# New stage orders for all engines of an eight-core graph network, fewer zero products in the fill, last MLP2 group in halves

### What does this kernel compute?

```python
x = _layernorm(x + _L0_gnn_ref(x, W, adj))          # masked attention, 4 heads of 32
x = _layernorm(x + _L1_gnn_ref(x, W, adj, bias))    # three weights: diagonal, upper, lower neighbours
x = _layernorm(x + _L2_gnn_ref(x, adj, W1, ...))    # A_hat @ x, 128->256, batchnorm, relu, 256->128, batchnorm
x = _layernorm(x + _L3_gnn_ref(x, adj, Wg0, ...))   # two graph layers, then LSTMs over windows of 1, 2, 3, 4
# in L2
agg = einsum('nm,bmd->bnd', A_hat, features)
h = relu(batchnorm(agg @ W1.T + b1, g1, be1))       # statistics over all 64 x 128 rows
out = batchnorm(h @ W2.T + b2, g2, be2)
```

### What was edited?

All tables are replaced: the turn, fill and drain tables of TensorE, ScalarE, VectorE and GpSimd, and the three of the tail. They hold the same stages with the same dependencies; the turn is cut at another place, so that the fill tables are shorter and the drain tables longer. The new orders were computed for a fill without most zero products, and with GpSimd's and VectorE's work placed apart from each other. `CLOCK_GAPS` goes from 6 + 4 + 5 + 5 + 5 = 25 zero products to 2 + 2 = 4. In MLP2 the last group is multiplied in two halves of 256 columns, the second into bank S1, with statistics of their own.

```diff
         CLOCK_DRAIN, CLOCK_BN = 2, 5
-        CLOCK_GAPS = {("scores", 0): (YB, 6), ("transpose", 0): (ZB, 4), ("anorm_t", 0): (ZB, 5),
-                      ("transpose", 3): (YB, 5), ("transpose", 5): (YB, 5)}
+        CLOCK_GAPS = {("scores", 0): (YB, 2), ("transpose", 0): (ZB, 2)}
...
         TURN_PE = (
-            ("attend", 1), ("neighbours", -3), ("aggregate", -5), ("scores", 4), ("scores", 5), ("transpose", 3),
-            ("queries", 2), ("attend", 2), ("keys", 2), ("scores", 6), ("aggregate", -4), ("attend", 3),
-            ("transpose", 4), ("mix", -5), ("aggregate", -3), ("scores", 7), ("hidden", -3), ("aggregate", -2),
-            ("mix", -4), ("attend", 4), ("transpose", 5), ("mix", -3), ("values", 2), ("mix", -2), ("transpose", 6))
+            ("attend", -2), ("transpose", -1), ("keys", 1), ("scores", 1), ("scores", 2), ("aggregate", -8),
+            ("attend", -1), ("transpose", 0), ("mix", -9), ("aggregate", -7), ("hidden", -4), ("attend", 0),
+            ("transpose", 1), ("mix", -8), ("aggregate", -6), ("mix", -7), ("scores", 3), ("values", 1),
+            ("attend", 1), ("transpose", 2), ("mix", -6), ("neighbours", -3), ("aggregate", -5), ("queries", 2),
+            ("scores", 4))
...
         FILL_PE = (
-            ("first_products", 0), ("keys", 0), ("queries", 0), ("scores", 0), ("values", 0), ("keys", 1), ("scores", 1), ("queries", 1),
-            ("transpose", 0), ("scores", 2), ("values", 1), ("attend", 0), ("transpose", 1), ("scores", 3),
-            ("anorm_t", 0), ("transpose", 2), ("queries", 2), ("keys", 2), ("attend", 1), ("transpose", 3),
+            ("queries", 0), ("first_products", 0), ("keys", 0), ("scores", 0), ("values", 0), ("scores", 1),
+            ("keys", 1), ("queries", 1), ("transpose", 0), ("scores", 2), ("values", 1), ("attend", 0),
+            ("transpose", 1), ("scores", 3), ("keys", 2), ("attend", 1), ("transpose", 2), ("queries", 2),
+            ("scores", 4), ("anorm_t", 0), ("attend", 2), ("transpose", 3), ("scores", 5), ("values", 2),
...
         TURN_POOL = (
-            ("x1_low_0", -2), ("x1_biased", -3), ("xt_high", 2), ("q_low", 1), ("x1_low_1", -2), ("first_sum", -1),
-            ("x2_rstd", -3), ("xt_low", 2), ("x1_rstd", -1), ("x1_apply", -1), ("v_third", 1))
+            ("x1_rstd", -2), ("x1_apply", -2), ("x1_low_0", -2), ("v_third", 0), ("x1_biased", -3), ("q_low", 1),
+            ("x1_low_1", -2), ("first_sum", -1), ("x2_rstd", -3), ("xt_high", 2), ("xt_low", 2))
...
         def second_layer_vector(dve):
             def turn(t):
...
                 need(dve, mlp_mm, g + 1)
+                if g == G - 1:
+                    dve.bn_stats(stats_slot(bn_stats2, G - 1), bank[g % BUFS_B][:, 0:T // 2]).then_inc(y2_stat, 1)
+                    need(dve, mlp_mm, G + 1)
+                    dve.bn_stats(stats_slot(bn_stats2, G), S1[:, T // 2:T]).then_inc(y2_stat, 1)
+                    return
...
         def second_layer_tensor(pe):
...
+                if g == G - 1:
+                    pe.wait_ge(wg_centred, 1)
+                    halves = (out[:, 0:T // 2], slice(0, T // 2)), (S1[:, T // 2:T], slice(T // 2, T))
+                else:
+                    halves = ((out, slice(0, T)),)
+                for to, cols in halves:
+                    for k in range(HID):
...
+                        mm = pe.matmul(to, w2t[:, k, :], hid[:, p, k, cols], start=(k == 0), stop=(k == HID - 1))
+                    mm.then_inc(mlp_mm, 1)
...
-                    need(pe, y2_stat, G - (G - 1 - i) % BUFS_B if i < BUFS_B else 0)
+                    need(pe, y2_stat, G - (G - 1 - i) % BUFS_B if i < BUFS_B else G + 1)
```

More of the change, by code:

```diff
@@ L138, in build @@
         bn_stats1 = sb("bn_stats1", [128, HID, EARLY * 6 + 3 + (G + 1 - EARLY) * 6])
[L139 removed]
+        bn_stats2 = sb("bn_stats2", [128, EARLY * 6 + 3 + (G + 1 - EARLY) * 6])
         bn_fin = sb("bn_fin", [128, 3, 6])
@@ L378, in build @@
-            ("q_full", 2), ("x1_high_1", -1), ("probs_high", 4), ("sums_out", -3), ("exp", 5), ("hidden_out_0", -3),
-            ("hidden_out_1", -3), ("exp", 6), ("probs_high", 5), ("sums_out", -2), ("x2_apply", -2))
+            ("hidden_out_1", -5), ("probs_high", -3), ("exp", -2), ("sums_out", -10), ("x2_apply", -4),
+            ("v_first", 0), ("probs_high", -2), ("exp", -1), ("agg_high", -4), ("sums_out", -9), ("q_high", 1),
+            ("v_second", 0), ("x1_high_0", -2), ("probs_high", -1), ("exp", 0), ("k_high", 1), ("sums_out", -8),
@@ L380, in build @@
+            ("q_full", 1), ("probs_high", 0), ("x1_high_1", -2), ("exp", 1), ("sums_out", -7), ("hidden_out_0", -4))
         TURN_DVE = (
[L381 to L384, removed]
@@ L385, in build @@
-            ("hidden_stats_0", -4), ("max", 3), ("v_left", 1), ("attention_scale", 1), ("probs_low", 2),
-            ("attention_out", 1))
+            ("attention_out", -3), ("agg_low", -4), ("max", 0), ("attention_scale", -2), ("attention_out", -2),
+            ("probs_low", -1), ("max", 1), ("attention_scale", -1), ("k_low", 1), ("attention_out", -1),
+            ("second_sum", -3), ("probs_low", 0), ("x2_stats", -3), ("x2_moments", -3), ("max", 2),
+            ("attention_scale", 0), ("x1_stats", -1), ("probs_low", 1), ("attention_out", 0), ("x1_moments", -1),
@@ L408, in build @@
[L408 to L412, removed]
@@ new lines, in build @@
+            ("row_bias", 0), ("attend", 4), ("transpose", 6), ("keys", 3), ("attend", 5), ("scores", 8),
+            ("transpose", 7), ("scores", 9), ("values", 3), ("attend", 6), ("transpose", 8), ("scores", 10),
+            ("aggregate", 0), ("scores", 11), ("attend", 7), ("transpose", 9), ("aggregate", 1), ("mix", 0),
+            ("attend", 8), ("aggregate", 2), ("queries", 4), ("transpose", 10), ("keys", 4), ("aggregate", 3),
+            ("attend", 9), ("mix", 1), ("scores", 12), ("transpose", 11), ("mix", 2), ("scores", 13), ("mix", 3),
@@ new lines, in build @@
+            ("attend", 10), ("transpose", 12), ("values", 4), ("scores", 14), ("aggregate", 4), ("attend", 11),
+            ("transpose", 13), ("aggregate", 5), ("mix", 4), ("scores", 15), ("mix", 5), ("aggregate", 6),
+            ("attend", 12), ("transpose", 14), ("queries", 5), ("scores", 16), ("scores", 17), ("neighbours", 0),
+            ("attend", 13), ("transpose", 15), ("mix", 6), ("scores", 18), ("aggregate", 7), ("scores", 19),
+            ("keys", 5), ("attend", 14), ("transpose", 16), ("mix", 7), ("aggregate", 8), ("hidden", 0),
@@ new lines, in build @@
+            ("aggregate", 9), ("attend", 15), ("transpose", 17), ("mix", 8), ("mix", 9), ("aggregate", 10),
+            ("attend", 16), ("transpose", 18), ("aggregate", 11), ("values", 5), ("mix", 10), ("attend", 17),
+            ("neighbours", 1), ("queries", 6), ("scores", 20))
+        FILL_ACT = (
+            ("first_high", 0), ("q_high", 0), ("weights_high", 0), ("k_high", 0), ("v_first", 0), ("exp", 0),
+            ("v_second", 0), ("q_high", 1), ("probs_high", 0), ("exp", 1), ("k_high", 1), ("v_first", 1),
+            ("probs_high", 1), ("exp", 2), ("k_high", 2), ("probs_high", 2), ("q_high", 2), ("exp", 3),
+            ("q_full", 2), ("v_second", 1), ("probs_high", 3), ("exp", 4), ("v_first", 2), ("probs_high", 4),
+            ("exp", 5), ("v_second", 2), ("q_high", 3), ("probs_high", 5), ("exp", 6), ("exp", 7), ("probs_high", 6),
+            ("k_high", 3), ("q_full", 3), ("x1_high_0", 0), ("probs_high", 7), ("exp", 8), ("x1_high_1", 0),
+            ("probs_high", 8), ("exp", 9), ("sums_out", 0), ("v_first", 3), ("probs_high", 9), ("sums_out", 1),
+            ("exp", 10), ("v_second", 3), ("sums_out", 2), ("q_high", 4), ("probs_high", 10), ("exp", 11),
+            ("k_high", 4), ("sums_out", 3), ("q_full", 4), ("probs_high", 11), ("exp", 12), ("x1_high_0", 1),
+            ("x1_high_1", 1), ("probs_high", 12), ("exp", 13), ("sums_out", 4), ("v_first", 4), ("probs_high", 13),
+            ("sums_out", 5), ("exp", 14), ("x2_apply", 0), ("probs_high", 14), ("sums_out", 6), ("exp", 15),
+            ("agg_high", 0), ("v_second", 4), ("exp", 16), ("probs_high", 15), ("sums_out", 7), ("q_high", 5),
+            ("x1_high_0", 2), ("k_high", 5), ("q_full", 5), ("x1_high_1", 2), ("probs_high", 16), ("sums_out", 8),
+            ("exp", 17), ("hidden_out_0", 0), ("sums_out", 9))
@@ new lines, in build @@
+        FILL_DVE = (
+            ("q_low", 0), ("mask", 0), ("first_low", 0), ("degrees", 0), ("max", 0), ("v_left", 0), ("max", 1),
+            ("weights_low", 0), ("q_low", 1), ("probs_low", 0), ("max", 2), ("attention_scale", 0),
+            ("scale_adjacency", 0), ("attention_out", 0), ("probs_low", 1), ("v_left", 1), ("attention_scale", 1),
+            ("max", 3), ("attention_out", 1), ("probs_low", 2), ("max", 4), ("attention_scale", 2), ("anorm_t", 0),
+            ("attention_out", 2), ("k_low", 2), ("probs_low", 3), ("max", 5), ("attention_scale", 3), ("v_left", 2),
```

(96 more changed lines are left out.)

92 lines of the change are left out of this document (5 added, 87 removed), and 73 rows, old and new, of tables (DRAIN_ACT, DRAIN_DVE, DRAIN_POOL, FILL_POOL).

### What does the profiler show before the change?

The page is one execution under the profiler, slowest core; times in us unless marked ns, Lnnn a source line. Parts: engine busy times, 40 slices in busy tenths (PEclk is TensorE's granted clock), DMA queues, the critical chain, the costliest instruction groups (busy, mean ns, idle before and its releaser), DMA issues.

```text
span 349.8 us, 9627 instructions; the slowest of 8 cores (347.7 to 349.8 us)
## 1 busy us (share of the span) xinstructions
PE 338.4 (97%) x2844; PEld 295.5 (84%) x2844; DVE 300.3 (86%) x1445; ACT 301.6 (86%) x765; POOL 242.9 (69%) x388
## 2 busy tenths in 40 slices
PE   8999989999999999999999999999999998999994
PEld 4787989999998999999999999999764658679994
DVE  4889989989999999999999999988696896357766
ACT  3779989999999999999999999996769964778774
POOL 8496979989888988889888887889632334600133
PEclk9999999999999999999999999999999999999999
DMA  3167664445363464735636245100006000000001
GB/s 98 45 168 175 161 160 122 115 128 123 107 167 91 124 145 109 171 82 132 145 108 169 72 119 136 48 2 2 1 2 240 0 2 0 1 2 1 2 0 62
DMA packets 18469, 30.93 MB, mean 88 GB/s; under 512 B 3825, under 2 KB 5234, under 8 KB 18290
## 3 DMA queue, kind: packets, MB, share of 16 engines
q1 hardware_dynamic: 18274, 30.12, 33.7%
q10 hardware_dynamic: 144, 0.20, 0.2%
HBM read 11.43 MB, written 0.52 MB: 34 GB/s over the span
## 4 chain that ended last, share of the span: by engine, by line
PE 86%; ACT 5%; DVE 5%; issue 2%; POOL 1%; POOLq 0%; DVEq 0%; ACTq 0%
PE bank L1315 20%; PE bank L1342 11%; PE bank L1356 8%; PE bank L1438 7%; PE bank L956 7%; PE bank L1392 4%; PE bank L1496 4%; PE bank L972 4%; PE bank L101 3%; PE bank L739 3%; PE bank L1377 3%; PE bank L735 3%; PE bank L1374 2%; PE bank L1427 2%; ACT work_b L685 1%
## 5 line engine op out<-in xcount | busy, mean ns | idle before, releaser
L1612 ACT ACTIVATE work_a<-work_a 128x128 f32<-128x128 f32 x256 | 82.0, 400 | 2.2 <-DVE work_a L1805 2.1
L1805 DVE CUSTOM_DVE_ANT_0 work_a<-bank,mask 128x128 f32<-128x128 f32 x256 | 58.9, 286 | 1.3 <-issue 1.2
L1342 PE MATMUL bank<-w_l,work_a 128*128 128x128 f32 x384 | 52.9, 275 | 0.3 <-ACT work_a L1572 0.3
L1342 PEld LDWEIGHTS bank<-w_l,work_a 128*128 128x128 f32 x384 | 48.8, 191 | 0.9 <-ACT work_a L1572 0.6
L1717 DVE SCALAR_TENSOR_TENSOR probs_lo<-bank,probs_hi 128x512 f16<-128x512 f32 x64 | 43.4, 677 | 1.9 <-ACT probs_hi L1566 1.8
L1566 ACT ACTIVATE probs_hi<-bank 128x512 f16<-128x512 f32 x64 | 38.7, 605 | 2.6 <-PE bank L1356 1.4
L1356 PE MATMUL bank<-ident,work_a 128*128 128x128 f32 x256 | 39.5, 277 | 0.4 <-DVE probs_lo L1717 0.3
L1438 PE MATMUL bank<-k_head,q_pairs 128*128 128x256 f32 x224 | 35.2, 286 | 1.0 <-issue 1.0
L1922 POOL TENSOR_TENSOR work_a<-work_a,neg_half_wide 128x4 f32<-128x4 f32 (+1 forms) x34 | 33.2, 977 | 2.7
L1572 ACT COPY work_a<-bank 128x384 f32<-128x384 f32 x64 | 30.7, 483 | 4.2 <-PE bank L1315 3.8
L1438 PEld LDWEIGHTS bank<-k_head,q_pairs 128*128 128x128 f32 x224 | 31.6, 189 | 2.3 <-issue 1.4
(11 more groups left out here) (228 smaller groups left out, 1053.1 us busy)
## 6 DMA issues: line engine op xcount, KB each, us to landing
q_pairs<-q_parts SPq DMA_DIRECT2D x56, 128.0 KB, 2.3
k_head<-k_parts SPq DMA_DIRECT2D x56, 128.0 KB, 2.4
work_a<-in_xt SPq DMA_DIRECT2D x16, 256.0 KB, 3.5
work_a<-in_x SPq DMA_DIRECT2D x16, 256.0 KB, 3.8
k_head<-k_parts SPq DMA_DIRECT2D x56, 64.0 KB, 2.0
lstm_w<-in_lstm_w SPq DMA_DIRECT2D x1, 2048.0 KB, 9.2
out<-fin SPq DMA_DIRECT2D x2, 192.0 KB, 1.9
wqkv<-in_wqkv ACTq DMA_DIRECT2D x1, 192.0 KB, 4.1
```

The lines of the kernel that those rows point to most:

```text
L1342: mm = pe.matmul(z_bank(y)[:, b * D:(b + 1) * D], agg3[:, b % 2, k * N:(k + 1) * N], w_l1[:, k, :], start=(k == 0), stop=(k == 2))
L1612: e = act.activation(scores[:, b % 2, cols], scores[:, b % 2, cols], ACT.Exp, bias=neg_max[:, b % 2, h:h + 1], scale=-1.0)
L1805: op = dve.tensor_tensor_reduce(scores[:, b % 2, cols], (S0, S1)[b % 2][:, cols], mask[:], -1.0, 3.0e38, ALU.add, ALU.min, neg_max[:, b % ...
```

### How fast was the old version?

| | before |
|---|---|
| median time of 3 runs (lowest to highest) | 350.87 us (350.36 to 351.64) |
| the profiled execution's own time | 351.61 us |
| its span, slowest core | 349.8 us |
| spans of the 8 cores | 347.7 to 349.8 us |
| busy: TensorE, weight loads | 338.4 us (97%), 295.5 us (84%) |
| busy: ScalarE, VectorE, GpSimd | 301.6 us (86%), 300.3 us (86%), 242.9 us (69%) |
| share of the chain that ended last: TensorE, ScalarE, VectorE, issue | 86%, 5%, 5%, 2% |

### Faster or slower?

Run time went down by 1.2%.

The kernel after takes 346.98 us (346.77 to 347.61), the kernel before beside it 351.25 us: ratio 0.9878, 95% interval 0.9855 to 0.9901. That is 4.3 us faster. The profiled execution took 346.77 us, its slowest core's span is 345.1 us (343.3 to 345.1 us over the cores).

What follows compares the result with a forecast made beforehand. The prediction took TensorE to bound the kernel where the change acts, with ScalarE and VectorE close behind. From 350.9 us it subtracted 2.0 (fill) and 0.1 (MLP2) to get 348.8 us, between 346.2 and 351.9.

Steps and rivals of the forecast that it cites:

- The zeros in the fill: Fill: removing 21 of 25 zero products takes 4.5 us off TensorE, of which about 2 us comes back.
- The loop: nothing booked for nine turns: Loop, 60 to 200 us: TensorE fully busy, ScalarE and VectorE close behind, so a new turn order gains nothing.
- The drain: plus or minus 0.5 us: Drain, 200 to 260 us: TensorE has small gaps, so a new order may win or lose half a microsecond.
- MLP2 in halves: Last MLP2 group: about 0.35 of 0.70 us statistics hidden under the second half's products, net gain 0.1 us.
- the term of the weight loads: Last MLP2 group: four more weight loads of 0.19 us each take back most of the hidden statistics' gain.
- The feared side, a falling clock: Fill: idle TensorE drops from 2.4 to 1.2 GHz, giving about 353 us; slower by over 0.3% had chance 0.23.

### Why was the prediction right or wrong?

The kernel became 4.3 us faster (346.98 against 351.25 us, ratio 0.9878, interval 0.9855 to 0.9901), inside the range of 346.2 to 351.9 us, and 1.8 us below the 348.8 us forecast: the gain is twice the 2.1 us that were forecast. The direction was right; the account behind it was right only in part.

**The main cause.** It is the new orders taken together, with the zeros gone. They shorten the loop with its hand-over by about 2 us and the drain by 0.9 us, and with them the removal of 21 zero products, worthless in the old orders, leaves the fill 1.6 us shorter (differences of the core medians of both traces, 4.75 us in all with 0.2 us of MLP2). Four times show that the parts depend on each other. With the zeros removed alone the kernel took 351.85 us beside 351.31 us before (ratio 1.003, 1.001 to 1.005). With the new orders and all 25 zeros it took 349.89 us (ratio 0.9956). With both it takes 346.98 us: the zeros are worth nothing in one set of orders and 2.9 us in the other. With only the fill in the new order and the zeros removed, the 1.1 us won up to batch 16 (the end of VectorE's row maxima of that batch, as all batch numbers here) is lost again in the old turns (ratio 1.0021, 0.9993 to 1.0050).

**The zeros in the fill: 2.0 us forecast.** The step was that 4.5 us of TensorE work goes, and that the gaps of VectorE and ScalarE let about 2 us come back. The fill of the kernel after is 1.6 us shorter up to batch 16, so the size is near, but it is near by luck: with all 25 zeros the new orders are 2.0 us longer than the old ones up to there (61.05 against 59.06 us), and removing the zeros then gives 3.6 us back. In the trace of the kernel after VectorE works 9.88 of 10 us from 20 to 30 us where it worked 8.94, as the step supposed. What it left out is that the gaps don't close by themselves, although stretches of zeros stood on the chain that ended last (1.08 us for five): removed alone they gained nothing. With the old orders TensorE stands idle in their place (busy 9.96 of 12 us from 12 to 24 us) while ScalarE waits up to 1.63 us for maxima whose scores come late. When just those scores and maxima were moved forward, they ended 2.0 us earlier and the time stayed (ratio 1.0002, 0.9972 to 1.0032): another wait, of 1.87 us, took its place. Which of the many small moves of the new fill order lets the gaps close isn't shown.

**The loop: nothing booked for nine turns.** This step failed. I read ScalarE's 98% and TensorE's 100% as a turn with nothing to win, and the loop with its hand-over gave about 2 us, as much as the whole forecast. From batch 24 to 52, seven turns, the trace goes from 103.11 to 101.92 us, and from batch 16 to 24 from 31.40 to 30.55 us (core by core 0.6 us). From 60 to 190 us TensorE is 100% busy and waits for no other engine in either trace, so the time must lie in its products. The chain shows it there. In the kernel before, the keys' three products and the neighbours' eight stand right behind an attend; the first transposes below do too, the last do not. The three products on top are the queries', of the same shapes as the keys', right behind a transpose (start us, us, what):

```profile
105.64 0.70 PE bank L1315 x3
...
106.71 0.78 PE bank L1315 x3
...
108.85 0.47 PE bank L1356 x4
...
116.64 0.44 PE bank L1356 x4
...
117.43 0.97 PE bank L1392 x8
```

In the kernel after all four attends are followed by transposes, and the same keys and neighbours stand behind something else:

```profile
102.23 0.47 PE bank L1367 x4
102.70 0.70 PE bank L1326 x3
...
113.84 0.89 PE bank L1403 x8
```

So 0.08 us twice is saved, and 0.03 us twice is paid: 0.10 us per turn. Read from one batch's maxima to those four batches on, the steady turn goes from 14.65 us (batches 32 to 48) to 14.56 us, so that this is all of it. Over seven turns it makes 0.6 to 0.7 of the 1.19 us. The other half microsecond stands in the turns next to a change of tables: of the seven before, the first two take 14.88 and 14.68 us and the last 14.95 us, where all seven take 14.56 us after; why is open. The pace goes with the turn table: with only the fill's order old it is 14.56 us, with only the fill's order new 14.65 us. The cost of a product behind an attend is read from the traces of both kernels; the run meant to test it put keys and neighbours behind attends again, opened waits of 0.41 and 0.50 us for other engines and took 361.39 us, so it left that cost untested.

**The drain: plus or minus 0.5 us.** Mis-sized: 0.9 us came back (66.79 to 65.87 us). It belongs to the pair of new turn and new drain. The new drain order behind the old turn was 1.1 us longer than the old one (ratio 1.0033), and the old drain order behind the new turn made the kernel 354.67 us: one wait of TensorE for GpSimd's low part of x took 3.2 us, and behind it the granted clock fell to half on five of eight cores, for 0.9 to 2.2 us more.

**MLP2 in halves: 0.1 us.** The mechanism holds; the term of the weight loads was mis-sized. The halves add five weight loads, not four, and they cost nothing: from the start of the last group's first product to the end of its last one it is 1.73 us before (287.05 to 288.78) and 1.73 us after (281.61 to 283.34). The first two lines are of the kernel before, the others of the kernel after (timeline: start us, us):

```profile
287.05 1.02 PE L739 MATMUL bank<-work_b,w2t 128*128 128x512 f32 x2
288.38 0.40 PE L735 MATMUL bank<-hid_lo,w2t_hi 128*128 128x512 f32 x1
...
281.61 0.59 PE L750 MATMUL bank<-work_b,w2t 128*128 128x256 f32 x2
283.06 0.28 PE L747 MATMUL bank<-hid_lo,w2t_hi 128*128 128x256 f32 x1
```

Behind the last product stand 0.41 us of statistics instead of 0.70 us; from relu to the first normalised output it is 29.45 us against 29.66 us in the kernel with only that and the tail undone. It is 0.2 us, seen in the traces only, below what the times can tell. The new tail tables, which the prediction gave nothing, are worth about as much: from the first normalised output to the end five of eight cores need 0.2 to 0.3 us less, three do not.

**The feared side, a falling clock.** In the profiled execution of the kernel after it did not happen in the fill: the granted clock stayed at 1.00, 2.4 GHz, on all cores, as it did with the zeros alone removed, where TensorE was idle for 2 of 12 us. The Trainium skill, in "TensorE: Matmul & The Clock Gate", Part 1, says that the gate sets the clock by how busy TensorE has been. The traces agree in so far as a TensorE that stays mostly busy kept its 1.00. But the fear was not empty. In the profiled execution of the kernel with the new fill, turn and drain orders, 4 zeros and the old tail, one core of eight fell to 0.50 from about 31 to 34 us, behind a wait of 1.14 us, and ended the maxima of batch 16 at 59.51 us where the others did at 56.79 to 58.19 us. So with few zeros a single core can lose over a microsecond to the clock in the fill. The loss is small beside the gain, and how often it comes isn't shown; nor was it tried what the four zeros that are left guard.

**GpSimd and VectorE kept apart.** The prediction gave this no term, and none is seen. VectorE's busy time is 300.3 us before and 300.2 us after, GpSimd's 242.9 and 242.5 us, and single operations are as long (probs_low 677 and 679 ns). The Trainium skill, in "SBUF — State Buffer", section "SBUF: two separate sides", says that the two engines share one port pair that is an exclusive lock for some kinds of VectorE instruction: whichever engine starts first has it for its whole instruction, and the other is blocked. No run here shows such a wait; the durations give no sign of one that the new orders removed, and placing the two apart wasn't tried by itself.

### What carries over to other kernels?

When three engines are 96 to 100% busy in fixed orders, an order is one piece from fill to drain: a part of it that is better by itself (1.1 us in the fill) is paid back where the old part takes over. Judge filler work by taking it away alone and also by putting it back into the new order; here the first answer was no gain and the second 2.9 us. That filler stands on the chain that ended last does not yet mean that its time comes back. And a busy share of 100% on TensorE is no proof of a floor: look at what the chain gives for the same products in different neighbourhoods. And look at the clock of every core, not of the slowest alone, behind a wait that a new order opens.

### What did the runs show that was not expected?

The same three products took 0.78 us behind an attend (128 x 68 bf16 products) and 0.70 us elsewhere, eight took 0.97 against 0.89 us, and four transposes 0.47 against 0.44 us, without an idle time in the profile. Two stages moved by one or two places in one engine's turn cost 1.6 us in each of nine turns. With the old drain order behind the new turn every core waited 3.2 us in the same place, and yet the granted clock fell to 0.50 on five cores and stayed at 1.00 on three, which ended the drain 0.9 to 2.2 us sooner.
